# Joining three planes of expert output: twelve 512 KB loads on three queues instead of twenty-four of 256 KB on two

## The edit

The 24 loads become 12, each of one plane and two batches: 512 KB, 4 KB of each partition. SyncE issues those of plane 0, ScalarE those of plane 1, GpSimd those of plane 2. Planes 0 and 1 count on one semaphore; plane 2 counts on another (one of the MoE's store semaphores), and VectorE waits for it only ahead of the third add. The stores of even batches are issued by SyncE, those of odd ones by ScalarE. The adds themselves, their order and sizes stay.

```diff
+    m["y_out"] = [(y_out[u], 16 * ((tiles + U - 1 - u) // U)) for u in range(U)]
...
-    def rows(eng, b, k):
-        ts = slice(b * QT, (b + 1) * QT)
-        eng.dma_start(got[:, k, ts, :], planes[k, :, ts, :]).then_inc(row_in[b][0], 16)
+    def rows(eng, g, k):
+        ts = slice(g * 2 * QT, (g + 1) * 2 * QT)
+        eng.dma_start(got[:, k, ts, :], planes[k, :, ts, :]).then_inc(row_in[g][0], 16)
...
         @block.sync
         def _(sp):
-            for b in range(B):
-                rows(sp, b, 0)
-                if b % 2 == 0:
-                    rows(sp, b, 2)
-            for b in range(B):
+            for g in range(B // 2):
+                rows(sp, g, 0)
+            for b in range(0, B, 2):
                 sp.wait_ge(joined, TOP1 * (b + 1))
                 sp.dma_start(out[:, b * QT * D:(b + 1) * QT * D], tile2(x, b)).then_inc(stored, 16)
             sp.wait_ge(stored, 16 * B)
 
         @block.scalar
         def _(act):
-            for b in range(B):
-                rows(act, b, 1)
-                if b % 2 == 1:
-                    rows(act, b, 2)
+            for g in range(B // 2):
+                rows(act, g, 1)
+            for b in range(1, B, 2):
+                act.wait_ge(joined, TOP1 * (b + 1))
+                act.dma_start(out[:, b * QT * D:(b + 1) * QT * D], tile2(x, b)).then_inc(stored, 16)
+
+        @block.gpsimd
+        def _(pool):
+            for g in range(B // 2):
+                pool.dma_start(got[:, 2, g * 2 * QT:(g + 1) * 2 * QT, :], planes[2, :, g * 2 * QT:(g + 1) * 2 * QT, :])\
+                    .then_inc(third_in[g][0], 16)
 
         @block.vector
         def _(dve):
             for b in range(B):
-                dve.wait_ge(row_in[b][0], row_in[b][1] + 16 * TOP1)
+                dve.wait_ge(row_in[b // 2][0], row_in[b // 2][1] + 16 * 2)
                 for k in range(TOP1):
+                    if k == 2:
+                        dve.wait_ge(third_in[b // 2][0], third_in[b // 2][1] + 16)
```

More of the change, by code:

```diff
@@ L1896, in join1 @@
     planes = m["ys1"].rearrange("(k p t) d -> k p t d", p=P, t=NT)
-    row_in = m["row_in"]
+    row_in, third_in = m["row_in"], m["y_out"]
     joined, stored = sem("j1_joined"), sem("j1_stored")
     x = m["x"]
-    def rows(eng, b, k):
-        ts = slice(b * QT, (b + 1) * QT)
-        eng.dma_start(got[:, k, ts, :], planes[k, :, ts, :]).then_inc(row_in[b][0], 16)
+    def rows(eng, g, k):
+        ts = slice(g * 2 * QT, (g + 1) * 2 * QT)
+        eng.dma_start(got[:, k, ts, :], planes[k, :, ts, :]).then_inc(row_in[g][0], 16)
     with nc.Block(no_gpsimd_drain=True) as block:
```

## What the kernel has to compute

```python
shared = relu(xt @ sW1 + sb1) @ sW2 + sb2
top_p, top_i = lax.top_k(softmax(xt @ router_W + router_b), 3)
cw = zeros((n, E)).at[arange(n)[:, None], top_i].set(top_p)
h = relu(einsum('nd,edh->neh', xt, eW1) + eb1)
ye = einsum('neh,ehd->ned', h, eW2) + eb2
x = x + (shared + einsum('ned,ne->nd', ye, cw)).reshape(b, l, d)
```

## Where the time went without the edit

| | before |
|---|---|
| median of 3 runs | 1124.63 us (1124.49 to 1128.2) |
| the profiled execution's own time | 1126.56 us |
| its span | 1124.8 us |
| span of the join's instructions and transfers | 1099.5 to 1124.8 us |
| VectorE busy in them | 16.15 us |

### Profiler output for the unedited kernel

How to read it: one execution, slowest core, us unless ns; L and a number is a source line. 1 busy time by engine, 2 the same in 40 slices (tenths; PEclk the granted TensorE clock), 3 DMA queues, 4 the chain that set the end, 5 groups by cost and what they waited for, 6 DMA issues and landing times. The chain is left out here.

```text
span 1124.8 us, 23448 instructions
## 1 busy us (share of the span) xinstructions
PE 950.3 (84%) x7994; PEld 803.7 (71%) x7995; DVE 581.8 (52%) x1689; ACT 442.6 (39%) x1000; POOL 344.9 (31%) x368
## 2 busy tenths in 40 slices
PE   6999999974788887888755999997999687999990
PEld 4677777763577776778745999995777574788870
DVE  2656656562578875887840000001587652455555
ACT  2545544440577665767611111110343130333320
POOL 2121111001335552555660111111126560344440
PEclk9999999997788997889857999997999789999995
DMA  7098999001534422443207655513333121344338
GB/s 225 9 338 294 421 424 423 16 2 43 136 100 133 137 79 73 125 137 102 76 34 282 213 187 187 187 52 113 120 137 140 70 101 35 111 129 129 122 99 308
DMA packets 80241, 170.06 MB, mean 151 GB/s; under 512 B 10400, under 2 KB 55856, under 8 KB 74000
## 3 DMA queue, kind: packets, MB, share of 16 engines
q1 hardware_dynamic: 63616, 91.05, 26.1%
q0 software_dynamic: 13632, 73.37, 16.9%
q10 hardware_dynamic: 2896, 4.35, 1.1%
HBM read 83.85 MB, written 84.89 MB: 150 GB/s over the span
## 5 line engine op out<-in xcount | busy, mean ns | idle before, releaser
L1479 POOL DMA_INDIRECT ys<-r_all,to x85 | 81.3, 956 | 269.4 <-DVE r_all L1442 160.3
L1401 PE MATMUL bank<-w_all,r_all 128*128 x616 | 146.9, 380 | 0.0
L900 ACT ACTIVATE r_all<-bank,r_all 128x256 f32<-128x256 f32 x256 | 108.4, 480 | 60.9 <-DVE r_all L951 59.5
L1401 PEld LDWEIGHTS bank<-w_all,r_all 128*128 128x128 f32 x616 | 110.6, 190 | 12.1 <-issue 0.4
L791 PE MATMUL bank<-ident,r_all 128*128 128x128 f32 x512 | 93.6, 313 | 3.9 <-issue 3.9
L951 DVE TENSOR_REDUCE r_all<-bank 128x2 f32<-128x512 f32 x128 | 86.2, 681 | 17.8 <-PE bank L781 17.3
L1442 DVE COPY r_all<-bank 128x256 f32<-128x256 f32 x23 | 9.8, 425 | 162.1 <-PE bank L1401 162.1
L1367 PE MATMUL bank<-r_all,w_all 128*128 128x128 f32 x736 | 87.4, 278 | 4.6 <-DMA w_all<-in_w 4.6
L781 PE MATMUL bank<-w_all 96*128 96x256 bf16 x256 | 56.7, 309 | 41.0 <-ACT r_all L900 27.8
L957 POOL TENSOR_TENSOR r_all<-r_all 128x512 f16<-128x512 f32 x64 | 76.4, 1195 | 43.2 <-ACT r_all L907 43.2
L1367 PEld LDWEIGHTS bank<-r_all,w_all 128*128 128x128 f32 x736 | 85.5, 195 | 5.1 <-issue 5.0
(11 more groups left out here) (199 smaller groups left out, 1831.5 us busy)
## 6 DMA issues: line engine op xcount, KB each, us to landing
zs<-z_all POOLq DMA_DIRECT2D x15, 2304.0 KB, 21.6
w_all<-in_w SPq DMA_DIRECT2D x31, 1024.0 KB, 5.0
zs<-z_all POOLq DMA_DIRECT2D x8, 2112.0 KB, 17.3
r_all<-zs SPq DMA_DIRECT2D x62, 144.0 KB, 2.1
w_all<-in_ew SPq DMA_DIRECT2D x12, 640.0 KB, 5.2
w_all<-k_parts SPq DMA_DIRECT2D x16, 384.0 KB, 4.6
q_parts<-w_all SPq DMA_DIRECT2D x24, 128.0 KB, 2.4
k_parts<-w_all SPq DMA_DIRECT2D x8, 384.0 KB, 2.6
```

Of the source, the lines that this page charges most:

```text
L900: ins = act.activation(p[:, h % 2, q, :], s_ps[h % 2][:, q * S:(q + 1) * S], ACT.Exp, bias=nmax[:, h % 2, q:q + 1])
L1401: ins = pe.matmul(y_ps[p][:, 0:D], hT[:, p, i, :], w2[:, bass.ds(e * (MK * D) + i * D, D)], start=(i == 0), stop=(i == MK - 1))
L1479: pool.indirect_dma_start(ys, bass.IndirectOffsetOnAxis(m["to"][:, j:j + 1], 0), y[:, u, :], None).then_inc(y_out[u], 16)
```

## Forecast, written ahead of the run

In the join, VectorE's adds and full DMA engines were taken as close limits. Start 1105.8 + 16.6 of adds + 0.4 of waits + 2.9 for the last store gave span 1125.7, 0.9 more; median 1124.6 + 0.9 = 1125.5 us, range 1123.3 to 1128.3.

## On the chip

Change in run time: +0.26%.

| | before | after |
|---|---|---|
| median | 1125.01 us (22 runs) | 1127.44 us (22 runs, 1122.2 to 1131.05) |
| ratio after / before | | 1.0026, 95% interval 1.0014 to 1.0038 |
| span of the profiled execution | 1124.8 us | 1125.0 us |
| first load of the join issued at | 1099.60 us | 1097.08 us |
| join, from there to the end | 25.2 us | 27.9 us |

The change costs 2.4 us by the medians. The two profiled spans differ by only 0.2 us, because the profiled execution of after happened to reach the join 2.5 us sooner, with no change in what stands ahead of it. In the seven profiled executions of this document the join began anywhere between 1096.1 and 1099.9 us.

What follows compares the result with a forecast made beforehand.

Steps and rivals of the forecast that it cites:

- VectorE's adds set the end of the join, and nothing in the change shortens them: Join: VectorE needs 24 adds of 0.69 us, 16.6 us; the last store lands 2.9 us after they end.
- Saved issue time frees nothing, since the engines were full: Join's loads: SyncE's 6.07 us of issuing 12 loads, now four, gains nothing, as full DMA engines set the pace.
- Larger transfers might raise the rate a little, and the adds would take over: Join's loads: any higher rate is capped at once by the adds, 18 of 24 already running without a gap.
- The coarser start costs 1.1 us, and from there VectorE goes on almost without a gap (0.4 us of waits): Join's start: first add at about 1105.8, 1.1 us later; then 16.6 us of adds and some 0.4 of waits.
- GpSimd's queue as the danger: Plane 2's loads: at 2.3 MB per 21.6 us and 5 us late, about 1131.5 us; slower by over 0.5%: 0.05.
- The stores' second queue doesn't shorten the last store: Join's end: the last store already left right behind its add, so it still takes 2.9 us.

## Looking back

### Why the prediction was right, and which term was mis-sized

The main cause of the 2.4 us: one plane on each of three queues, in loads of 512 KB, brings bytes in the wrong order. GpSimd's queue started last and moved nothing for about 4 us after its issue, and from then on each queue got a third of the rate, whatever VectorE needed next. The first load of plane 2 landed 9.3 us after its issue, and VectorE stood 3.24 us ahead of its third add, where the kernel before had one wait of 0.51 us behind its sixth. When that third add started, 3.36 MB had moved and 1.57 MB were needed.

Four runs of the changed kernel with one thing altered show this. With plane 2 given to the other two queues the join took 25.9 us instead of 27.9 (25.2 before), and the whole kernel 0.9994 of the time before. With 256 KB loads on the same three queues the join took 25.1 us. With only the first load of plane 2 moved to SyncE's queue the join stayed at 27.9 us: the first gap fell to 2.10 us and a second of 1.02 us opened at a load of SyncE's. So the late start of one load isn't the whole of it; the equal shares of three queues make the rest, and no run parts the two in microseconds. With the other two queues held back until it had landed, GpSimd's first load landed in 4.1 us.

- *VectorE's adds set the end of the join, and nothing in the change shortens them.* Right for the adds themselves: 24 of 0.69 us before and after, 22 of them in one stretch in the changed kernel. But the added wait costs 0.08 us in most batches (0.10 us between two adds instead of 0.02), and the sum had nothing for it. VectorE's busy stretches grew from 16.69 to 16.98 us.
- *Saved issue time frees nothing, since the engines were full.* The outcome is right: SyncE's issuing of loads fell from 6.07 to 2.44 us, and the first add still started 5.2 us into the join (5.1 before). The reason holds only from the third microsecond on: the share was 0.74 in the first 5 us before, and in the changed kernel 0.00, 0.75 and 0.96 in the first three.
- *Larger transfers might raise the rate a little, and the adds would take over.* Right: 0.41 to 0.42 MB/us against 0.4, and all loads were in long before VectorE was through. The last store took 2.5 us instead of 2.9, as it found emptier engines: a share of 0.35 from 1119 to 1121, where the kernel before still had 1.05 from 1117.5 to 1121.9. How much of that is the higher rate, and how much the later adds, no run shows; with 256 KB loads on three queues the last store took 2.6 us.
- *The coarser start costs 1.1 us, and from there VectorE goes on almost without a gap (0.4 us of waits).* This is the term that was mis-sized. It assumed that the three planes come evenly from the start. The first add wasn't late, only 0.1 us, as planes 0 and 1 had the engines to themselves for 4 us. The third add was: the gap was 3.24 us instead of some 0.4. With plane 2 on the other two queues VectorE ended 23.3 us into the join, against the 23.2 us forecast (1122.8 - 1099.6); with GpSimd's queue, 25.4 us. That match is partly luck: the adds there began 5.3 us in and waited 0.99 us later, where the forecast had 6.2 us and 0.4, and their stretches took 17.0 us instead of 16.6.
- *GpSimd's queue as the danger.* The right place, with the wrong price: it was put at GpSimd's rate in the zero fills (2.3 MB in 21.6 us) and at the join's end. But that queue isn't slow, as it moved 0.39 MB/us while alone (0.94 MB in 2.4 us). It was late, by 4 us and not far from the 5 us allowed, and got a third, and that hurt at the join's beginning.
- *The stores' second queue doesn't shorten the last store.* Right: with all stores back on one queue the last store took 2.5 us, as with two, and the kernel 1.0029 of the time before.

The direction (slower, by less than 0.5%) and the range held, but the direction came by another wait than the one forecast: a loss of 0.9 us was forecast, made of a later first add, and it is 2.4 us by the medians and 2.7 us in the trace, made of a later third add. Of the 1.9 us between the 1125.5 us forecast and the 1127.4 measured, 0.4 lie in the time before, which was 1124.6 us over 3 runs and is 1125.0 over 22. The Trainium skill, page "DMA: Bandwidth & Descriptors", section "Issuing engines are not separate DMA queues", says that DMAs issued by several engines end on the same 16 DMA engines and interleave, so that issuing in parallel saves only sequencer time. This trace agrees: with three queues busy at 1106 to 1111 each moved 0.68 MB, together 0.41 MB/us, and with plane 2 on the other two queues the rate was the same (4.08 MB in 10 us).

### What to carry to other kernels

When the DMA engines are full, another queue adds no bandwidth (here 4.05 MB in 10 us with three queues, 4.08 with two); it changes the order in which bytes arrive. Put what is needed first on queues that start first, spread in the order of need, and keep the first piece small: one plane for each queue looks balanced, but makes the first result wait for the latest queue, while the others bring what nobody needs yet. And where a change acts on 2% of the span and runs scatter by some 0.3% to either side, compare the length of that stage in the traces, not the two spans.

### What the runs showed of the hardware that was not expected

- A queue that starts behind others starts late. GpSimd's first packets came 3.6 to 4.3 us after the issue beside two queues (four traces), and 1.0 to 1.4 us after it alone. SyncE's came 2.6 to 2.9 us after the issue beside a busy GpSimd queue, and within 1 us of it when it was first (1097.9 to 1098.05, issued at 1097.08). ScalarE's, issued at the same moment as SyncE's, came 1.4 to 2.0 us behind that issue in the six traces where the two go first, while the engines still had room (a share of 0.75 at 1098 to 1099 in the changed kernel). The same page of the Trainium skill, section "Latency and other measured facts", gives about 1 us to the first byte on GpSimd's path; the run with that queue alone agrees with it (1.0 to 1.4 us), those beside busy queues don't (3.6 us and more). That packets already handed to the engines go first is only argued; no run shows it.
- Queues share by packets, not by bytes. With 2 KB rows the three queues had 284, 286 and 285 packets in 5 us but 0.91, 0.52 and 0.52 MB, because GpSimd's packets were larger on average (3.2 KB against 1.8 KB). The same page of the Trainium skill, section "Queues, rings and completion order", says that each engine goes round robin between the queues at packet granularity; the equal counts agree with it, if what the trace counts as a packet is what the page means by one.
- In the join 4 KB rows moved 0.41 MB/us, with three queues (4.05 MB in 10 us) as with two (4.08 MB in 10 us, plane 2 on SyncE's and ScalarE's). 2 KB rows on two queues moved 0.38 to 0.40 (3.83 MB in 10 us with a dip in them, 0.40 at 1109.5 to 1113.5).
